# Storing and rereading the attention keys in two halves of the heads

**Profile.** How to read it: one execution, slowest core, us unless ns; L and a number is a source line. 1 busy time by engine, 2 the same in 40 slices (tenths; PEclk the granted TensorE clock), 3 DMA queues, 4 the chain that set the end, 5 groups by cost and what they waited for, 6 DMA issues and landing times. The chain is left out here.

```text
span 1154.6 us, 20937 instructions
## 1 busy us (share of the span) xinstructions
PE 990.3 (86%) x7428; PEld 685.7 (59%) x7428; DVE 619.1 (54%) x1890; ACT 510.9 (44%) x934; POOL 578.6 (50%) x874
## 2 busy tenths in 40 slices
PE   2478899889889898988988985799989999999994
PEld 1355666666566666766666763466655666556662
DVE  4256767666567675766766765588851222122221
ACT  0235565656557455555555655566621111111110
POOL 3334555546446364554553645165570545565555
PEclk8689999989889899889988999599999999999998
DMA  6224342433423434234234240222113344556522
GB/s 183 76 71 136 91 125 84 128 92 88 120 82 96 113 89 120 81 105 108 85 105 106 76 142 18 77 69 66 37 52 107 79 114 107 116 117 133 130 58 20
DMA packets 100829, 109.75 MB, mean 95 GB/s; under 512 B 32488, under 2 KB 87680, under 8 KB 100730
## 3 DMA queue, kind: packets, MB, share of 16 engines
q1 hardware_dynamic: 68576, 99.79, 30.8%
q0 software_dynamic: 30720, 7.92, 4.9%
q10 hardware_dynamic: 1434, 0.75, 0.3%
HBM read 70.60 MB, written 44.71 MB: 100 GB/s over the span
## 5 line engine op out<-in xcount | busy, mean ns | idle before, releaser
L691 DVE TENSOR_REDUCE score_max<-max_ring 100x1 f32<-100x361 f32 x512 | 268.1, 528 | 131.6 <-PE max_ring L1018 131.0
L1018 PE MATMUL max_ring<-k_stacked,q_stacked 96*100 96x361 bf16 x512 | 177.3, 348 | 85.8 <-DMA k_stacked<-k_rows 81.4
L541 POOL TENSOR_TENSOR q_stacked<-minus_max_T,quarter_rows_bf 32x800 bf16<-32x800 bf16 x64 | 97.1, 1517 | 287.0 <-ACT minus_max_T L882 287.0
L844 ACT ACTIVATE probs<-scores 121x800 f32<-121x800 f32 x189 | 158.2, 837 | 42.6 <-PE scores L1039 41.1
L1703 POOL DMA_INDIRECT out<-y,output_row x64 | 126.7, 1980 | 26.1 <-issue 26.1
L1018 PEld LDWEIGHTS max_ring<-k_stacked,q_stacked 96*100 96x100 bf16 x512 | 67.2, 131 | 121.5 <-issue 107.0
L1787 ACT ACTIVATE expert_silu<-gate_psum 128x500 f32<-128x500 f32 (+1 forms) x48 | 28.1, 586 | 209.9 <-PE up_psum L1740 209.9
L1817 DVE TENSOR_TENSOR hidden<-expert_silu,up_psum 128x500 f32<-128x500 f32 (+1 forms) x48 | 32.3, 674 | 154.8 <-ACT expert_silu L1787 154.8
L1067 PE MATMUL sum_bank<-probs,v 120*32 120x100 f32 (+1 forms) x3072 | 109.8, 262 | 4.1 <-ACT probs L844 3.8
L1039 PE MATMUL scores<-q_stacked,k_stacked 128*121 128x200 bf16 x756 | 106.7, 266 | 0.0
L1067 PEld LDWEIGHTS sum_bank<-probs,v 120*32 120x32 f32 (+1 forms) x3072 | 65.8, 112 | 62.2 <-ACT probs L844 35.3
(11 more groups left out here) (206 smaller groups left out, 1780.7 us busy)
## 6 DMA issues: line engine op xcount, KB each, us to landing
k_stacked<-k_rows SPq DMA_DIRECT2D x96, 180.5 KB, 3.4
k_rows<-k_hi_and_lo SPq DMA_DIRECT2D x32, 361.0 KB, 3.1
ctx_raw<-in_ctx SPq DMA_DIRECT2D x32, 360.0 KB
q_stacked<-q_of_pairs_rows SPq DMA_DIRECT2D x96, 100.0 KB, 2.7
expert_rows_weighted<-zeros SPq DMA_DIRECT2D x16, 503.9 KB
rows<-expert_rows_weighted SPq DMA_DIRECT2D x16, 503.9 KB
q_of_pairs_rows<-q_of_pairs SPq DMA_DIRECT2D x32, 200.0 KB, 1.9
expert_gate<-in_w_gate SPq DMA_DIRECT2D x16, 352.0 KB, 5.9
```

The lines of the kernel that those rows point to most:

```text
L541: nc.gpsimd.tensor_tensor(qt[b % 3][MAX, slots(k), :, :], mT[MAX, :].unsqueeze(1).to_broadcast([32, HH, LQ]) .rearrange("p (g i) q -> p g ...
L691: nc.vector.reduce_max(mx[b % 2][:, h:h + 1], mring[h % 2][0:LQ, 0:LK], axis=X).then_inc(max_emptied[h % 2], 1)
L844: nc.scalar.activation(probs[u % 2][0:KN[u % KT], :, :].rearrange("p (c h) q -> p c (h q)", c=2), score_banks(b, u)[0:KN[u % KT], :, 0:4 * ...
L1018: nc.tensor.matmul(mring[i][0:LQ, 0:LK], qt[b % 3][ALL, 2 * g + k, i, :], kt[b % 3][ALL, 2 * g + k, :], start=True, stop=True).then_inc(ma ...
```

**Timings so far.**

- time, median of 3 runs: 1166.56 us (1165.63 to 1168.68)
- profiled execution, its own time: 1156.28 us
- its span in the profile: 1154.6 us
- TensorE matmul busy (PE): 990.3 us, 86%
- VectorE busy (DVE): 619.1 us, 54%
- ScalarE busy (ACT): 510.9 us, 44%
- GpSimd busy (POOL): 578.6 us, 50%
- mean granted TensorE clock: 0.926
- reads of the stacked keys: 96, of 180.5 KB, median 3.4 us from issue to landing
- stores of the keys: 32, of 361.0 KB, median 3.1 us

**Reference program.**

```python
q = (Qn @ Wq.T).reshape(B, LQ, H, DH_Q)        # B=32, LQ=100, H=16, DH_Q=16
k = (Kn @ Wk.T).reshape(B, LK, H, DH_Q)        # LK=361
v = (V @ Wv.T).reshape(B, LK, H, DH_V)
L = jnp.einsum('bqhd,bkhd->bhqk', q, k) / TEMP
L = jnp.clip(L, -10000.0, 10000.0)
A = jax.nn.softmax(L, axis=-1)
O = jnp.einsum('bhqk,bkhd->bqhd', A, v).reshape(B, LQ, DIM_O)
```

**Modification.** The store and the reads of the keys are each split by key block k, with a semaphore for each half. K0 is stored once its own block is taken; the store of K1 comes after the reads of the queries in SyncE's order, and then come the reads of K0 and of K1, three each. A read of one half writes every second slot of the stacked tile. ScalarE waits for the store of the half that it overwrites. TensorE waits for the first half at head 0 and for the second at head 8.

```diff
--- before.py
+++ after.py
@@ -379,9 +379,9 @@
         mrow_done = sem("minus_max_rows_done")
         qt_cleared, kt_ones = sem("q_stacked_cleared"), sem("k_stacked_ones_set")
         q_kept = [sem(f"q_rows_written{s}") for s in range(2)]
-        k_kept = [sem(f"k_rows_written{s}") for s in range(2)]
+        k_kept = [[sem(f"k_rows_written{s}_{k}") for k in range(KH)] for s in range(2)]
         qt_loaded = [sem(f"q_stacked{s}") for s in range(3)]
-        kt_loaded = [sem(f"k_stacked{s}") for s in range(3)]
+        kt_loaded = [[sem(f"k_stacked{s}_{k}") for k in range(KH)] for s in range(3)]
         raw_done = sem("raw_scores_done")
         clipped = sem("scores_clipped")
         scores_done = sem("scores_done")
@@ -452,11 +452,11 @@
                     sp.dma_start(q_rows[s], qd[s][:, :, :, :, :].rearrange("p l k i q -> p (l k i q)")
                                  ).then_inc(q_kept[s], 16)
 
-                def keep_k(b):
+                def keep_k(b, k):
                     s = b % 2
-                    wait_emptied(sp, "K1", b)
-                    sp.dma_start(k_rows[s], k2[s][:, :, :, :].rearrange("p l k t -> p (l k t)")
-                                 ).then_inc(k_kept[s], 16)
+                    wait_emptied(sp, f"K{k}", b)
+                    sp.dma_start(k_rows[s].rearrange("p (l k t) -> p l k t", l=2, k=KH)[:, :, k, :],
+                                 k2[s][:, :, k, :]).then_inc(k_kept[s][k], 16)
 
                 def stack_q(b):
                     s, w = b % 2, b % 3
@@ -470,13 +470,13 @@
                     sp.dma_start(qt[w][64:96, :, :, :].rearrange("p (g k) i q -> p g (k i q)", k=KH),
                                  src[1]).then_inc(qt_loaded[w], 16)
 
-                def stack_k(b):
+                def stack_k(b, k):
                     s, w = b % 2, b % 3
-                    sp.wait_ge(k_kept[s], 16 * (b // 2 + 1))
-                    src = k_rows[s].rearrange("(g p) (l c) -> l p g c", g=4, l=2)
+                    sp.wait_ge(k_kept[s][k], 16 * (b // 2 + 1))
+                    src = k_rows[s].rearrange("(g p) (l k t) -> l k p g t", g=4, l=2, k=KH)
                     for c in range(3):
-                        sp.dma_start(kt[w][32 * c:32 * c + 32, :, :].rearrange("p (g k) t -> p g (k t)", k=KH),
-                                     src[c % 2]).then_inc(kt_loaded[w], 16)
+                        sp.dma_start(kt[w][32 * c:32 * c + 32, slots(k), :], src[c % 2, k]
+                                     ).then_inc(kt_loaded[w][k], 16)
 
                 sp.wait_ge(kt_ones, 3)
                 sp.wait_ge(qt_cleared, 3)
@@ -487,9 +487,11 @@
                         load_ctx(sp, ins, m, t + 4, t % 2)
                     if has(t + 2):
                         keep_q(t + 2)
-                        keep_k(t + 2)
+                        keep_k(t + 2, 0)
                         stack_q(t + 2)
-                        stack_k(t + 2)
+                        keep_k(t + 2, 1)
+                        for k in range(KH):
+                            stack_k(t + 2, k)
                     if t % 2 == 0 and has(t):
                         zero_rows(t // 2)
                     if t == B - 2:
@@ -830,9 +832,9 @@
 
                 def k_high(b, k):
                     wait_filled(act, f"K{k}", b)
-                    if b > 1 and k == 0:
-
-                        act.wait_ge(k_kept[b % 2], 16 * (b // 2))
+                    if b > 1:
+
+                        act.wait_ge(k_kept[b % 2][k], 16 * (b // 2))
                     nc.scalar.activation(k2[b % 2][:, 0, k, :], bank_of(f"K{k}", b)[:, 0:LK], ACT.Identity,
                                          bias=m.kb[:, k:k + 1]).then_inc(kh_done, 1)
 
@@ -1011,7 +1013,8 @@
                 def scores_for_max(b, h, clips):
                     if h == 0:
                         pe.wait_ge(qt_loaded[b % 3], copies(b // 3 + 1))
-                        pe.wait_ge(kt_loaded[b % 3], copies(b // 3 + 1))
+                    if h % HH == 0:
+                        pe.wait_ge(kt_loaded[b % 3][h // HH], copies(b // 3 + 1))
                     if 8 * b + h // 2:
                         pe.wait_ge(max_emptied[h % 2], 8 * b + h // 2)
                     k, g, i = h // HH, h % HH // 2, h % 2
```

**Effect.** New time over old: 0.9014, so faster.

| | before | after |
|---|---|---|
| time, median of 4 runs | 1167.62 us (1165.63 to 1172.3) | 1052.83 us (1051.79 to 1054.72) |
| ratio to before, 95% interval | | 0.9014 (0.8983 to 0.9044) |
| profiled execution, its own time and span | 1156.28 and 1154.6 us | 1054.72 and 1053.0 us |
| mean granted clock of that execution | 0.926 | 0.958 |

The kernel is 9.9% faster: 114.8 us by the medians, 101.6 us by the two profiled spans. The first fence is from the page of the kernel after: its head, its busy times, the scores for the maxima, the one queue of SyncE and the keys' transfers (KB each, median us from issue to landing).

A forecast was written before the change was run, and what follows sets the result against it. The prediction took TensorE to be the bound, stopped by one wait for the stacked keys at head 0. It summed 1166.6 - 55 (wait) - 27 (clock) + 2 (cost) to about 1086 us, between 1052 and 1126.

The forecast's parts named there:

- TensorE is the bound, and one wait stops it: Where the change acts, TensorE is busy almost without a gap except at head 0's wait for stacked keys: 67.5 us.
- The chain: From VectorE's first half of the keys to head 0: store lands before 370, reads start near 370.5, land at 375.3.
- I take off 55 of the 67.5 us: At head 0 of each batch, TensorE's 29 waits for the stacked keys total 67.5 us; 55 us of that goes.
- The clock: TensorE's granted clock falls to 0.66 after the stop shown, 0.93 over all steps, worth 44 us; 27 us comes back.
- The cost: 2 us given back for later context loads and smaller packets, DMA engines being 97% busy in the burst around the stop.
- The rival: Doubled pieces crowd the one DMA queue, first half lands late, VectorE and TensorE stall mid-step: about 1170 us; slower 0.04.

**Why the prediction was right in its direction and its mechanism, and too small.**

The forecast was 1086 us, between 1052 and 1126. The measured 1052.83 us lies only 0.8 us inside the lower edge of that range.

**The main cause.** TensorE stood at the first head of each batch for the whole way of that batch's keys to DRAM and back, 67.5 us in 29 waits, and its clock was low behind most of them. With the first half of the keys stored as soon as it exists, and the second half awaited only at head 8, the kernel after has no such wait once the pipeline is full, and TensorE is busy 19.6 to 19.8 us in every 20 from 100 to 580 us, at a granted clock of 1.00. It needs both parts. With the split wait but one late store the kernel took 1091.29 us; with the early store but the whole wait, 1100.33 us; with both, 1052.83 us. The parts do not add up: each against the kernel before of its own set, the first takes off 7.1%, the second 6.3% and both 9.9% (the halved reads are in all three). Each of them shortens the same wait.

**What bounds the kernel.** "TensorE is the bound, and one wait stops it": right. Its idle time in attention went from 81.6 to 11.0 us, and no other wait took its place.

**The chain.** "The first half's reads start near 370.5, land by 375.3, and head 0 should hardly wait": right in substance. In a step of the kernel after the six reads go out from 356.70 us, the first half's in front, and head 0 follows at about 361.5 without a stop. The reads leave 0.9 us after the store of the second half is issued (355.79), where in a step of the kernel before they left 4.3 us after the store of the whole (369.56 and 373.88), because the half that they read was stored earlier. The step that failed is "I take off 55 of the 67.5 us". That left 12.5 us of waits for a first half that would come barely in time. It had been timed with the 4.8 us of the whole reads, and half-sized reads land 2.5 us after their issue where whole ones took 3.4. All 67.5 us went, and some 5 more at the start of the pipeline, while other gaps grew by about 2; idle time in attention fell by 70.6 us, 15.6 more than I took.

**The clock.** "The idleness also costs clock, I take back 27 us": the mechanism is shown. With the keys' way left as it was and 12 matmuls that nobody reads put into TensorE's wait, the mean granted clock of attention rose from 0.92 to 0.98, and the kernel took 1121.32 us instead of 1174.76. For the two profiled executions of before and after the size was right as well: the same matmuls were busy 28.7 us less. For the median the whole forecast was too small. The profiled execution of before is a mild one (1156.28 us, mean clock 0.926), and in two of the three later sets of runs that kernel read 0.906 to 0.919 and 1163 to 1185 us (the third has a median of 1161.83 us). The terms were read from the mild execution and taken off the median of the others. By the measured times this is 12.2 us of the miss: 10.3 us between 1156.28 and the median of 1166.56, and 1.9 us between 1054.72 and 1052.83. How much of it is clock is not shown, as the executions behind the median of the kernel before have no clock on record.

**The cost.** "2 us for later context loads and smaller packets": none was seen. The DMA engines' time for that queue went from 356 to 362 us, and VectorE has no wait for a context load in attention.

The miss of 33 us is made up of 15.6 (idle time), 1.7 (busy time in attention), 2.3 (outside attention), 2 (the cost) and 12.2 us (profile against median), which is 33.8 with the rounding of the forecast.

**The rival** of about 1170 us, in which more and smaller pieces crowd the queue, needed the first half to land as late as the whole did. Halving the reads alone, with both halves awaited at head 0, gave no gain and may have cost time: a ratio of 1.0164 (1.0075 to 1.0254) to the kernel before, which itself moved by 1.1% between sets. Such a price would fall on the second half, which in the kernel after has until head 8.

**A theory of mine that fell afterwards.** That the queries' reads, now ahead of the second store, had made the round trip shorter. With that order alone the ratio to the kernel before was 0.9975 (0.9923 to 1.0026).

**Left open.** The store of the whole keys took about 3 us in one step and over 4 in the next until the reads behind it could go. The long ones are nearly all of batches of even number, whose rows go to the first of two buffers, but a few such batches had a short one. The place of the queries' reads does not explain it, and no run shows what does.

**What to carry to other kernels.**

When an engine waits for data that take a long serial way, ask which part of them its next instructions read: send that part first and wait for the rest where it is used. Send and wait belong together; either of them alone, with the halved reads, gave about two thirds of the gain here.

A stop of TensorE costs its length and, behind most of the longer ones here, a slow stretch as well, so that a stop made shorter can bring more than it was shortened by. Filling the wait with useless matmuls is a cheap way to measure that second part before anything is rebuilt.

Check whether the profiled execution is a typical one: when its time and clock are off the median's, so are all terms read from it.

**What the runs showed of the hardware.**

The mean granted clock fell behind surprisingly short stops: in the kernel before, behind 22 of 24 stops of 1.56 us or more, to 0.50 to 0.70 over the next 5 us. (1.00 is the level of 2.4 GHz, 0.50 that of 1.2 GHz, and what lies between is a mix.) The length of the stop alone does not decide it: with the early store, the halved reads and TensorE waiting for both halves at head 0, the clock fell behind one of 1.53 us and not behind one of 2.51 us. In that kernel, a mean stop of 1.54 us instead of 2.33 left the clock at 1.00 behind 21 of 29 stops. Its waits fell by some 23 us (67.5 to 44.6), its time by 74 us. In the profiled executions, where the time fell by 57.5 us, TensorE's idle time in attention fell by 33 us and the busy time of the same matmuls by 25. The other 17 us lie between the profiles and the medians, and the profile before is the mild one told of above. The Trainium skill, "TensorE: Matmul & The Clock Gate", section "Loop structure matters more than you think", says to keep matmuls back to back, and that a long wait for a DMA between them, 8 us in its example, lets the clock drop to half its rate. The trace agrees, and shows the drop at much shorter waits already: behind 22 of 30 waits in the kernel before the 5 us read 0.50 to 0.70, and the kernel without the waits reads 1.00 from 100 to 580 us.

Cutting a transfer of 180.5 KB into two of 90.2 KB cost little of the DMA engines' time (356 to 362 us for the whole queue, with 39% more packets) and shortened the landing of each from 3.4 to 2.5 us. The issue is what doubles: three reads were issued in 1.25 us, six take 2.67 us where nothing holds them up.

The run-to-run spread goes with the clock. Kernels with long stops spread over 1151 to 1185 us at 0.925 to 0.906; the kernel after, with hardly a stop, spreads over 1051.8 to 1054.7 us at 0.958 to 0.962.
